# Written-out batches, a new spread of side work, and ternary values on VectorE in an attention and feed-forward kernel

## The edit

The loop over passes 1 to 6 is written out like the other passes, with all counts as constants. The side work stands at other steps. hT gets a second buffer, and the load of xn goes out a pass earlier. The ternary values, three passes by GpSimd before, are made by VectorE in two, without the factor 0.5, which goes into ffnW (with its sign). The second normalising goes from ScalarE to GpSimd. The routing is spread over 12 steps, two instructions a step, from 8 steps of three.

```diff
-FIRST_STATISTICS, FIRST_NORM = (1, 4), (2, 4)
-SECOND_STATISTICS, SECOND_NORM = (3, 5), (4, 2)
-LOGIT_EXP, ROUTING, ROUTING_STEPS, COUNTS = (5, 0), (5, 1), 8, (7, 2)
+FIRST_STATISTICS, FIRST_NORM, SECOND_STATISTICS = (0, 4), (1, 6), (3, 5)
+LOGIT_EXP, ROUTING, ROUTING_STEPS, TERNARY, COUNTS = (4, 3), (4, 4), 12, (6, 1), (7, 6)
...
 BESIDE = {
-    (0, 0): [("AT", 6, 1, -1)], (0, 1): [("AT", 6, 2, -1)], (0, 2): [("qx", 2, 0)], (0, 3): [("AT", 6, 3, -1)],
-    (0, 4): [("v", 0, 0)], (0, 5): [("v", 1, 0)], (0, 6): [("v", 2, 0)], (0, 7): [("AT", 7, 0, -1)],
+    (0, 0): [("AT", 6, 1, -1)], (0, 1): [("AT", 6, 2, -1)], (0, 2): [("qx", 2, 0)], (0, 3): [("AT", 6, 3, -1), ("g", 3, -1)],
+    (0, 4): [("v", 0, 0)], (0, 5): [("v", 1, 0)], (0, 6): [("v", 2, 0)], (0, 7): [("AT", 7, 0, -1), ("v", 3, 0)],
     (1, 0): [("AT", 7, 1, -1)], (1, 1): [("AT", 7, 2, -1)], (1, 2): [("qx", 3, 0)], (1, 3): [("AT", 7, 3, -1)],
-    (1, 4): [("v", 3, 0)], (1, 5): [("PV", 3, -1)], (1, 6): [("vl", 0)], (1, 7): [("AT", 0, 0, 0)],
+    (1, 5): [("PV", 3, -1)], (1, 7): [("AT", 0, 0, 0), ("ao", 0, -1)],
     (2, 0): [("AT", 0, 1, 0)], (2, 1): [("AT", 0, 2, 0)], (2, 2): [("qx", 4, 0)], (2, 3): [("AT", 0, 3, 0)],
-    (2, 4): [("ao", 0, -1)], (2, 6): [("ao", 1, -1)], (2, 7): [("AT", 1, 0, 0)],
-    (3, 0): [("AT", 1, 1, 0), ("g", 0, 0)], (3, 1): [("AT", 1, 2, 0)], (3, 2): [("qx", 5, 0)], (3, 3): [("AT", 1, 3, 0)],
-    (3, 4): [("g", 1, 0)], (3, 5): [("PV", 0, 0)], (3, 6): [("g", 2, 0)], (3, 7): [("AT", 2, 0, 0)],
-    (4, 0): [("AT", 2, 1, 0), ("g", 3, 0)], (4, 1): [("AT", 2, 2, 0)], (4, 2): [("qx", 6, 0), ("hT", 0, 1)],
-    (4, 3): [("AT", 2, 3, 0), ("hT", 1, 1)], (4, 4): [("q", 0, 1)], (4, 5): [("q", 1, 1)], (4, 6): [("h2T", 0, -1)],
-    (4, 7): [("AT", 3, 0, 0), ("lg", 1)],
-    (5, 0): [("AT", 3, 1, 0), ("h2T", 1, -1)], (5, 1): [("AT", 3, 2, 0)], (5, 2): [("qx", 7, 0)], (5, 3): [("AT", 3, 3, 0)],
-    (5, 5): [("PV", 1, 0)], (5, 6): [("ff", 0, -1)], (5, 7): [("AT", 4, 0, 0)],
-    (6, 0): [("AT", 4, 1, 0)], (6, 1): [("AT", 4, 2, 0)], (6, 3): [("AT", 4, 3, 0), ("oT", 1)], (6, 4): [("k", 0, 1)],
-    (6, 5): [("ff", 1, -1)], (6, 6): [("k", 1, 1)], (6, 7): [("AT", 5, 0, 0)],
-    (7, 0): [("AT", 5, 1, 0), ("un", 1)], (7, 1): [("AT", 5, 2, 0), ("qx", 0, 1)], (7, 3): [("AT", 5, 3, 0)],
-    (7, 5): [("qx", 1, 1)], (7, 6): [("PV", 2, 0)], (7, 7): [("AT", 6, 0, 0)],
+    (2, 4): [("ao", 1, -1)], (2, 5): [("vl", 0)], (2, 6): [("g", 0, 0)], (2, 7): [("AT", 1, 0, 0)],
+    (3, 0): [("AT", 1, 1, 0), ("hT", 0, 1)], (3, 1): [("AT", 1, 2, 0), ("hT", 1, 1)], (3, 2): [("qx", 5, 0)],
+    (3, 3): [("AT", 1, 3, 0)], (3, 4): [("q", 0, 1)], (3, 5): [("PV", 0, 0)], (3, 7): [("AT", 2, 0, 0)],
+    (4, 0): [("AT", 2, 1, 0), ("q", 1, 1)], (4, 1): [("AT", 2, 2, 0)], (4, 2): [("qx", 6, 0)],
+    (4, 3): [("AT", 2, 3, 0), ("lg", 1)], (4, 5): [("g", 1, 0)], (4, 7): [("AT", 3, 0, 0)],
+    (5, 0): [("AT", 3, 1, 0), ("h2T", 0, -1)], (5, 1): [("AT", 3, 2, 0), ("h2T", 1, -1)], (5, 2): [("qx", 7, 0)],
+    (5, 3): [("AT", 3, 3, 0)], (5, 4): [("g", 2, 0)], (5, 5): [("PV", 1, 0)], (5, 7): [("AT", 4, 0, 0)],
+    (6, 0): [("AT", 4, 1, 0), ("oT", 1)], (6, 1): [("AT", 4, 2, 0)], (6, 2): [("k", 0, 1)], (6, 3): [("AT", 4, 3, 0)],
+    (6, 4): [("k", 1, 1)], (6, 5): [("ff", 0, -1)], (6, 6): [("qx", 0, 1)], (6, 7): [("AT", 5, 0, 0)],
+    (7, 0): [("AT", 5, 1, 0)], (7, 1): [("AT", 5, 2, 0), ("ff", 1, -1)], (7, 2): [("qx", 1, 1)], (7, 3): [("AT", 5, 3, 0)],
+    (7, 4): [("un", 1)], (7, 5): [("PV", 2, 0)], (7, 7): [("AT", 6, 0, 0)],
 }
...
-        hT = sb("hT", [P, KC, T])
+        hT = sb("hT", [P, 2, KC, T])
...
-        def iterations(eng, body):
-
-            body(-1, "pre")
-            body(0, "first")
-            with eng.Fori(1, NB - 1) as i:
-                body(i, "mid")
-            body(NB - 1, "last")
-            body(NB, "tail")
+        def iterations(body):
+
+            for i in range(-1, NB + 1):
+                body(i, kind_at(i))
...
-                    if w == 0 and kind != "pre" and after:
-
-                        aux_is_full(sp, i, kind, ("hT", KC - 1, 0))
-                        sp.dma_start(xn[:], rows_of(x, i + 1)).then_inc(x_for_norm, 16)
+                    if w == 4 and i + 2 < NB:
+
+                        aux_is_full(sp, i, kind, ("hT", KC - 1, 1))
+                        sp.dma_start(xn[:], rows_of(x, i + 2)).then_inc(x_for_norm, 16)
...
-                        if (w, k) == (3, 4):
+                        if (w, k) == (4, 0):
                             root(i - 1, 1)
-                        if (w, k) == (5, 1):
-                            taken(pool, i, kind, ("h2T", KC - 1, -1))
-                            pool.sem_inc(pool_passed, 1)
-                            nc.gpsimd.tensor_scalar(above, h2, TH_X, SC_X, ALU.is_gt, ALU.mult).then_inc(compared, 1)
-                        if (w, k) == (5, 2):
-                            nc.gpsimd.tensor_scalar(h2, h2, -TH_X, SC_X, ALU.is_lt, ALU.mult).then_inc(compared, 1)
-                        if (w, k) == (5, 3):
-                            pool.wait_ge(compared, i * 2)
-                            nc.gpsimd.tensor_tensor(h2, above, h2, ALU.subtract).then_inc(xq_ready, 1)
-                        if (w, k) == (7, 0):
+                        if w == 4 and k < QT:
+                            pool.wait_ge(rstd_ready[1], i)
+                            last = nc.gpsimd.tensor_scalar(xh[:, k, :], xs[:, k, :], rstd[:, 1, k:k + 1],
+                                                           nbias[:, 1, k:k + 1], ALU.mult, ALU.add)
+                            if k == QT - 1:
+                                last.then_inc(xh_ready[1], 1)
+                        if (w, k) == (7, 2):
                             taken(pool, i, kind, ("ff", 1, -1))
                             nc.gpsimd.tensor_tensor(xh[:], xs[:], xh[:], ALU.add).then_inc(out_ready, 1)
...
-                link(nc.vector.tensor_tensor(ffnW[:], ffnA[:, 0], ffnL[:, 1], ALU.add))
+                link(nc.vector.tensor_tensor(ffnA[:, 1], ffnA[:, 0], ffnL[:, 1], ALU.add))
+
+                link(nc.vector.tensor_scalar(ffnW[:], ffnA[:, 1], -SC_X, None, ALU.mult))
...
+                def ternary():
+
+                    taken(dve, i, kind, ("h2T", KC - 1, -1))
+                    above = xh[:].rearrange("p t c -> p (t c)")
+                    h2 = h2T[:].rearrange("p k n -> p (k n)")
+                    link(nc.vector.tensor_scalar(above, h2, TH_X, None, ALU.is_gt))
+                    nc.vector.scalar_tensor_tensor(h2, h2, -TH_X, above, ALU.is_lt, ALU.subtract).then_inc(xq_ready, 1)
...
-                                for k in range(3):
+                                for k in range(2):
                                     next(routing, None)
```

More of the change, by code:

```diff
@@ L46 @@
 QG = H * R * D // P
-FIRST_STATISTICS, FIRST_NORM = (1, 4), (2, 4)
-SECOND_STATISTICS, SECOND_NORM = (3, 5), (4, 2)
-LOGIT_EXP, ROUTING, ROUTING_STEPS, COUNTS = (5, 0), (5, 1), 8, (7, 2)
+FIRST_STATISTICS, FIRST_NORM, SECOND_STATISTICS = (0, 4), (1, 6), (3, 5)
+LOGIT_EXP, ROUTING, ROUTING_STEPS, TERNARY, COUNTS = (4, 3), (4, 4), 12, (6, 1), (7, 6)
 PREPARES = ((2,), (3,), (4,), (5,), (6,), (7,), (H,), (H + 1,))
 DEPTH = 4
-TURNED_TAKEN, FOLD, FOLD_TAKEN = (5, 1), (5, 2), (5, 4)
+TURNED_TAKEN, FOLD, FOLD_TAKEN = (3, 6), (3, 6), (4, 4)
 ADDS = {3: 0, 5: 1, 6: 2, 7: 3}
@@ L131, in started @@
 def started(i, which):
[L133 to L136, removed]
+    return sum(sum(map(which, AUX[kind_at(k)])) for k in range(-1, i))
 def nth(i, kind, item, which):
@@ L145, in nth @@
     old = item[:-1] + (item[-1] + 1,)
-    kinds = {kind_at(i - 1)} if isinstance(i, int) else {"first", "mid"}
-    left = {sum(map(which, AUX[k][AUX[k].index(old) + 1:])) for k in kinds}
-    return started(i, which) + (-min(left))
+    a = AUX[kind_at(i - 1)]
+    return started(i, which) - sum(map(which, a[a.index(old) + 1:]))
 def latest(kind, *items):
@@ L318, in build @@
         summed = sem("summed")
-        compared = sem("compared")
         scores_full = sem("scores_full")
@@ L329, in build @@
         pool_chain = sem("pool_chain")
-        pool_passed = sem("pool_passed")
-        sp_passed = sem("sp_passed")
         FIRST_DMAS, LATER_DMAS = 4, 5
@@ L485, in body @@
                         sp.wait_ge(masks_stored, (i + 1) * 16 + 16)
-                        sp.sem_inc(sp_passed, 1)
                         load_for_masking(1, 0)
@@ L499, in body @@
                                 load_for_masking(rel, h)
-                    if w == 6 and after:
-                        continue
                     if w == H - 1 and after:
-                        taken(sp, i, kind, ("qx", 0, 1))
-                        load_queries(0)
                         load_fourfold(1, 2)
                         load_for_masking(1, 2)
+                    for rel, h in prepares(kind, w):
+                        taken(sp, i, kind, ("qx", h, rel))
+                        load_queries(h)
```

(65 more changed lines are left out.)

## What the kernel has to compute

```python
mod = (_silu(L0_c) @ L0_wmod).reshape(8, 6, 1, -1)            # sa, ca, ga, sb, cb, gb per batch
ga = (2 * (ga >= 0) - 1) * jnp.maximum(jnp.abs(ga), 0.25)     # gb in the same way
h = _layernorm(x) * (1 + ca) + sa                             # x is (8, 512, 256)
x = x + ga * attn(h)
h = _layernorm(x) * (1 + cb) + sb
x = x + gb * ffn(h)
# attn: H, D, R, S, K = 8, 32, 6, 2, 2; q, k, v, g are products of h
scores = softmax(q @ Wgate)                  # 4 routed slots per head and token, the best 2 are kept
full   = [1/S, 1/S, w of the kept two], normalised;  mask = full != 0
qe, ke = (q @ Wq_exp, k @ Wk_exp) for 6 slots, times mask;  ve = v times mask
o = sum over slots of full * (softmax(qe @ ke.T / sqrt(D)) @ ve)
attn = (o * silu(g)) @ Wo
# ffn
x_q = where(h > 0.33, 0.5, where(h < -0.33, -0.5, 0))
ffn = x_q @ (ternary(weight, 0.2, 0.6) + rram_variation).T
```

## Baseline

| what | value |
|---|---|
| median of 3 runs | 1484.65 us (1482.34 to 1494.64) |
| the profiled execution, its own time | 1485.24 us |
| its span in the profile | 1483.3 us |
| TensorE (PE) busy | 1264.8 us, 85% |
| VectorE (DVE) busy | 1120.2 us, 76% |
| ScalarE (ACT) busy | 1008.5 us, 68% |
| GpSimd (POOL) busy | 873.8 us, 59% |
| mean granted TensorE clock | 0.941 of full speed |

### One profiled run, no edit

The page is one execution under the profiler, slowest core; times in us unless marked ns, Lnnn a source line. Parts: engine busy times, 40 slices in busy tenths (PEclk is TensorE's granted clock), DMA queues, the critical chain, the costliest instruction groups (busy, mean ns, idle before and its releaser), DMA issues. The chain is left out here.

```text
span 1483.3 us, 25140 instructions
## 1 busy us (share of the span) xinstructions
PE 1264.8 (85%) x7040; PEld 799.5 (54%) x7040; DVE 1120.2 (76%) x1711; ACT 1008.5 (68%) x2676; POOL 873.8 (59%) x991
## 2 busy tenths in 40 slices
PE   4569989997899978997989978999779979999782
PEld 3335555654466554654556545665546545565552
DVE  0567888878698786887868886887868878878741
ACT  1267778775677866876767856778658776878540
POOL 0146556566766576656745657665756576657654
PEclk9688999998999999999999999999899999999996
DMA  5353326331543316333353315433164332633100
GB/s 140 107 150 84 102 67 164 95 101 44 144 115 98 97 47 170 103 83 79 83 149 100 102 45 148 112 97 95 44 161 110 85 86 69 169 92 82 48 15 18
DMA packets 99880, 144.72 MB, mean 98 GB/s; under 512 B 13064, under 2 KB 47752, under 8 KB 99728
## 3 DMA queue, kind: packets, MB, share of 16 engines
q1 hardware_dynamic: 99712, 142.86, 36.7%
q10 hardware_dynamic: 16, 0.02, 0.0%
HBM read 49.75 MB, written 9.19 MB: 40 GB/s over the span
## 5 line engine op out<-in xcount | busy, mean ns | idle before, releaser
L548 POOL TENSOR_SCALAR probs<-probs,coef 128x512 f32<-128x512 f32 x768 | 559.6, 748 | 433.9 <-DVE coef L898 432.6
L731 ACT ACTIVATE probs<-scores,nmax 128x512 f32<-128x512 f32 x1024 | 697.1, 695 | 170.4 <-DVE nmax L935 163.7
L935 DVE TENSOR_REDUCE nmax<-scores 128x2 f32<-128x1024 f32 x512 | 619.9, 1217 | 129.2 <-PE scores L1020 94.1
L1020 PE MATMUL scores<-keys,queries 128*128 128x512 f32 x1024 | 405.4, 480 | 62.5 <-ACT probs L731 51.6
L1020 PE MATMUL aux<-ident,probs 128*128 128x128 f32 x3072 | 399.9, 281 | 10.8 <-DVE probs L903 3.5
L1020 PEld LDWEIGHTS aux<-ident,probs 128*128 128x128 f32 x3072 | 345.5, 143 | 66.9 <-issue 49.8
L1020 PEld LDWEIGHTS scores<-keys,queries 128*128 128x128 f32 x1024 | 170.6, 197 | 198.9 <-issue 98.0
L903 DVE SCALAR_TENSOR_TENSOR probs<-probs,coef 128x512 f32<-128x512 f32 x256 | 257.7, 1007 | 9.4 <-POOL probs L548 9.4
L633 ACT ACTIVATE AT<-aux 128x512 f32<-128x512 f32 x256 | 155.3, 607 | 135.2 <-PE aux L1020 118.2
L731 ACT ACTIVATION_READ_ACCUMULATOR probs<-scores,nmax 128x1 f32 x1024 | 218.1, 213 | 0.0
L562 POOL TENSOR_TENSOR q4m<-q,M 128x512 f32<-128x512 f32 x128 | 156.9, 1245 | 80.3 <-DMA M<-mask_rows 80.0
(11 more groups left out here) (127 smaller groups left out, 1056.8 us busy)
## 6 DMA issues: line engine op xcount, KB each, us to landing
queries<-stage SPq DMA_DIRECT2D x512, 128.0 KB, 2.8
q<-q_rows SPq DMA_DIRECT2D x64, 256.0 KB
M<-mask_rows SPq DMA_DIRECT2D x128, 128.0 KB
keys<-kT SPq DMA_DIRECT2D x128, 128.0 KB, 2.7
xn<-x SPq DMA_DIRECT2D x8, 512.0 KB, 7.0
q_rows<-qT SPq DMA_DIRECT2D x8, 512.0 KB, 3.2
xs<-x SPq DMA_DIRECT2D x8, 512.0 KB, 10.3
out<-xh SPq DMA_DIRECT2D x8, 512.0 KB, 8.8
```

The source lines that it names most:

```text
L548: last = nc.gpsimd.tensor_scalar(e, e, coef[:, h % 2, t, s:s + 1], 1.0, ALU.mult, ALU.mult)
L731: e = nc.scalar.activation(probs[:, w % 2, t, s, :], tile[:, n, :], ACT.Exp, bias=nmax[:, w % 2, t, s:s + 1], accum_out=den[:, w % 2, t, s ...
L935: nc.vector.tensor_reduce(nmax[:, w % 2, t, s0:s0 + 2], tile[:], X, ALU.max, negate=True).then_inc(nmax_ready, 1)
L1020: return nc.tensor.matmul(out_, lhs, rhs, start=start, stop=stop, **kw)
```

## On the chip

Change in run time: -5.7%.

The changed kernel took 1403.31 us (median of 4 runs, 1399.9 to 1408.21) beside 1487.64 us for the kernel before (4 runs on the same chip). The ratio is 0.9433, with a 95% interval from 0.938 to 0.9486: 84 us less. The forecast was 1402 us. The profiled execution of the changed kernel spans 1399.9 us, at a mean granted clock of 0.956 against 0.941.

What follows compares the result with a forecast made beforehand. The prediction took TensorE to bound the kernel and summed 1485 - 40 (loop turns) - 50 (ternary waits) + 7 (VectorE's new work) = 1402 us, with a range from 1360 to 1436 us.

Steps and rivals of the forecast that it cites:

- TensorE as the bound: Whole kernel: TensorE, busy 149.88 of 170 us, works in order, so its 20 us of standing per batch counts.
- at 7 to 9 us a turn I take off 40 us: Loop over six passes: it turns five times, and writing it out removes the turns, 40 us off.
- 43 us net forecast: Ternary values by VectorE: 50 us of TensorE's waits taken off, up to 7 us charged for VectorE's passes.
- I take off 50 us of the 62: TensorE's eight waits for ternary values, 62.1 us: 50 us go, the tail's 10.9 us wait being cut, not ended.
- the 2.5 us estimated: VectorE's two new ternary passes: 2.5 us together per batch, judged from a maximum over 128x1024 taking 1.23 us.
- The charge of 7 us for VectorE's new work: Ternary passes ahead of VectorE's maxima: 20 us in all, a third charged since VectorE has 34 us free per 170.
- shift waits without changing TensorE's sum; I count them as nothing: New spread of side work and second buffer of turned features: waits only move, no gain counted.
- the named way to 1510 us: Straight code stalls once a batch for instructions and VectorE's passes starve the score ring 3 us a batch; slower, chance 0.03.

## Review

### Why the prediction was right in the sum and wrong in its terms

The forecast was 1402 us and the kernel took 1403.3, a ratio of 0.943. That the sum came out is luck. Two terms were too large by 44 us, and two things that the sum didn't hold made up for it: what the two edits gain only together (some 21 us), and the new spread (24 us).

**The main cause.** The kernel gains 84 us mainly since TensorE stands less: in passes 1 to 6 it stood 113.7 us before and 61.3 after, 52 of the 65 us that these passes gained. The other 13 us are the same matmuls in less time, at a granted clock of 0.98 instead of 0.96. Writing the passes out and making the ternary values by VectorE, together and without anything else, took 60 us off (1487.6 to 1427.1). The new places of the side work, with what belongs to them, took the other 24 us (1427.1 to 1403.3).

**TensorE as the bound.** The prediction said that TensorE bounds the kernel and that what counts is its 20 us of standing a batch. That held for the whole: its busy time in one stretch of 170 us rose from 149.9 to 159.2 us, and the time of a pass fell from 172.9 to 162.0 us. It did not hold for every head, as the ternary values show.

**The loop: 40 us forecast, 24 measured.** With the six passes written out alone the kernel took 1463.8 us. The failing step is "at 7 to 9 us a turn I take off 40 us": it took VectorE's gap of 9.0 us for TensorE's loss. Over a turn TensorE stood 2.8 and 3.9 us and worked in between. And behind the turn stood other waits, as for the masks of the next batch, which GpSimd awaited for 5.9 us in one pass. So the last head of passes 1 to 5, which holds the turn, went from 27.5 to 23.4 us on average: a turn was worth some 4 us. Another 5 us came ahead of all turns, before pass 0; why isn't known.

The Trainium skill ("Advanced Engine Details and Errata", section "Control Flow Timing") gives about 51 ns for a branch and about 108 ns for one with a comparison. In the trace a turn of this loop costs far more than a branch at that figure: VectorE stood 8.99 us over one. The profile doesn't show what it did in that time.

**The ternary values: 43 us net forecast, 15 measured alone.** With VectorE's passes alone the kernel took 1472.9 us, and the whole gain was in the last pass and the tail (209.4 to 193.1 us). In the six passes before, TensorE's waits for the values vanished (43.9 us) and 2 us came of it. The failing step is "I take off 50 us of the 62": a wait in the middle of a pass was counted as lost time. Behind it VectorE was the next to end. It has the routing of the next batch in that head (head 5) as well; with the two passes on top it worked through the head without a gap of more than 0.5 us, and the head only went from 28.7 to 26.4 us. TensorE's waits for exponentials, which need VectorE's maxima, rose from 29.1 to 51.7 us. The last pass is the counter-test: with no batch after it, it has no routing, and the same head with the same wait of 7.2 us went from 27.3 to 18.5 us. In the tail, where nothing else runs, the wait fell by 8 us, from 10.9 to 3.0 us, as forecast.

The two passes themselves took 0.69 us and 1.23 to 1.60 us, close to the 2.5 us estimated. The Trainium skill ("VectorE: DVE Perf Modes", section "Mode 2×_2P — use both read ports for one tensor") says that a pass over one fp32 tensor in SBUF can put out two results a cycle. The trace agrees: the pass with one tensor took 0.69 us, the one with two tensors at least 1.23 us, over the same 128x1024.

The charge of 7 us for VectorE's new work has no run of its own. The passes take some 18 us in all, yet VectorE's busy time grew by 12 us with them in the loop (1120.2 to 1132.1) and by 1.5 us in the written-out kernel (1119.7 to 1121.2), in part since its mixing passes got shorter without GpSimd's beside them (by 7 and 9 us). What the new work cost lay in the head where VectorE was the limit.

**The two together.** Apart they gave 24 and 15 us, together 60. The interval of the pair's ratio is 21 us wide, so the 21 us by which they help each other are rough, and why they do wasn't settled. That the turn takes back what VectorE's passes win is not shown: with VectorE's passes in the loop, head 5 took 26.4 us in pass 6 too, which no turn follows, and 24.9 us once the passes were written out.

**The new spread: nothing forecast, 24 us measured.** The failing step is "shift waits without changing TensorE's sum; I count them as nothing". TensorE's busy time in passes 1 to 6 is nearly the same with both edits on the old spread and with the whole change (915.9 and 910.8 us), but its standing fell from 78.1 to 61.3 us. On the old spread the eight heads took 16.2 to 24.9 us in the mean, and the longest was full on VectorE (24.1 of 25.0 us in one pass) while the shortest was full on TensorE (15.9 of 15.9 us). With the change they took 19.1 to 23.3 us. Which of its parts carries it stays open. Not the second normalising: back on ScalarE, 1404.9 us. With the routing in 8 dense steps the kernel took 1412.6 us, 9 us more, of which the six passes hold only 2. Crowding the ternary passes into that routing as well cost no more, 1413.0 us, so VectorE's crowding in one head isn't shown to be it. With the chain from the routing to the next batch's masks and queries at its old steps, and the new order of DMA issues, the kernel took 1447.6 us. That run also delayed the masks: 6 of the 7 us that it added to a pass are in head 0, which waits for them. So it shows that the chain is sensitive and not how much of the 24 us it brought.

**The chances and the slower way.** Straight code that stalls for its instructions was the named way to 1510 us. It did not come: no VectorE maximum waits for issue in the kernel after.

### What to carry to other kernels

A wait on the bounding engine is worth its length only where no other engine is nearly full in the same stretch: here the same wait of 7 us gave 2 us in a head where VectorE was full and 9 us in one where it wasn't. Look at the busy time of every engine over that stretch, not over the kernel, before you take the wait off the sum. Where a pass has a fixed amount of side work, tabulate the busy time of each engine head by head. Here a spread with more even heads was faster by 24 us; that the evenness is the cause wasn't shown. And test the terms of a forecast one by one, since a sum that comes out can hide terms that are each far off.

### What the runs showed of the hardware

In this kernel a stand of TensorE cost twice, as the granted clock fell after it. In the kernel before TensorE stood 7.33 us for the ternary values, and 2.79 and 3.90 us around the turn; the first window below (us, busy us of PE, PEld, DVE, ACT, POOL, clock, DMA) holds the stretch behind the turn, the second the end of the wait for the values and what follows.

```profile
755.00:765.00 10.00, 8.05 (x28) 5.49 (x29) 8.24 (x14) 8.25 (x23) 7.54 (x11) 0.66 0.49 137
...
870.00:878.00 8.00, 4.17 (x10) 3.20 (x10) 4.42 (x7) 1.45 (x4) 6.12 (x7) 0.60 0.00 0
```

With the granted clock at 0.60 in that window, near the lower of its two levels (1.2 and 2.4 GHz), the 8 matmuls of ff behind the wait took 3.75 us, and 1.89 us where VectorE made the values and TensorE came to them without waiting for them.

VectorE's mixing pass (a 128x512 tile scaled and added) takes longer beside some passes of GpSimd. In the kernel before it took 0.74 us, as with GpSimd idle, beside GpSimd's first ternary pass, over one 128x1024 tensor, and 1.83 us beside the third, over two:

```profile
859.63 3.65 POOL L593 TENSOR_SCALAR xh<-h2T 128x1024 f32<-128x1024 f32 x1
862.44 0.74 DVE L903 SCALAR_TENSOR_TENSOR probs<-probs,coef 128x512 f32<-128x512 f32 x1
...
871.34 2.34 POOL L598 TENSOR_TENSOR h2T<-xh,h2T 128x1024 f32<-128x1024 f32 x1
872.40 1.83 DVE L903 SCALAR_TENSOR_TENSOR probs<-probs,coef 128x512 f32<-128x512 f32 x1
```

It was so in each of seven batches (1.83 to 2.82 us beside the third pass, 0.74 us beside the first). Work taken from GpSimd gave VectorE time back: in the written-out kernel the mixing passes took 249.5 us in all, and 240.1 us once VectorE made the ternary values.
